# Layer 0's expert gather carries the combine weights with the rows, and q and k are stored and loaded one batch at a time

## The chip, the cores and the metric

The kernel runs on one core of a Trainium2 chip. The metric is the device time of one execution in microseconds. Each figure given for a kernel is the median of several runs.

## What is computed

The reference is two transformer layers. Each normalises its input and adds an attention and a feed-forward part that both read the normalised input:

```python
xn = _layernorm(x)
x = x + _L0_attn_ref(xn, ...) + _L0_ffn_ref(xn, ...)
xn = _layernorm(x)
x = x + _L1_attn_ref(xn, ...) + _L1_ffn_ref(xn, ...)
```

x has 2 batches of 1024 tokens with 128 features; there are 16 heads of 8. Layer 0's attention keeps, in every row of scores, the 16 largest and sets the others to zero ahead of the softmax. Its feed-forward part is a mixture of 8 experts. Each takes 256 of 1024 source rows (the first batch's) by a list of indices, and its output is weighted and added back:

```python
gathered = x[tok]
h = gelu(einsum('ecd,edf->ecf', gathered, W1) + b1)
out_e = einsum('ecf,efd->ecd', h, W2) + b2
w = combine_weights[tok, e_ids]
out = zeros_like(x).at[tok].add(out_e * w)
```

Layer 1 has ordinary attention and a linear layer with block-quantised operands.

## The kernel before, in words

The program is five instruction streams written out by hand, one for each engine, with semaphores between them. Work within an engine runs in the order in which its stream has it.

**Attention** works in slots. One slot is one head, one batch and one half (512) of its query rows, so a layer has 64 slots; eight slots (two heads) make one turn of the loop, and `heads` writes the first turn out. Slot s of a turn has head s // 4, batch s % 4 // 2 and half s % 2 (`place`, L285). In each slot TensorE computes four score tiles of 128 x 1024 (`scores`, L1077). In layer 0 VectorE finds the 16 largest of every row by a MAX8, a MATCH_REPLACE8 and another MAX8 a tile (L895, L907, L901). One to three slots later the threshold, masks, exponentials and weighted values of the same slot follow on GpSimd, TensorE and ScalarE.

**The experts** lie inside layer 0's slots: one expert a turn, in six steps in slots 0, 1, 4, 5, 6 and 7. In slot 0 TensorE runs `gathered` (L1172) between score tiles 1 and 2: it waits for all 16 gathers and transposes the gathered rows. Between tiles 2 and 3 comes step 0 of the first expert (L1201); it waits until ScalarE has copied the transposed rows to SBUF (L710). Behind tile 3 TensorE waits for ScalarE's result of that step (L766, L767) before it goes on to slot 1.

**GpSimd's start.** Ahead of its attention stream, GpSimd gathers the combine weights (`wg`, 16 gathers of 128 rows of 8 values; 6 early ones and 10 behind the row gathers) and the normalised rows (`xg`, in the memory of E; 16 gathers of 128 rows of 128 values from `xn_d`, L465), waits for the weights, copies each expert's column to `wcol` (L471), clears `ffn_out` (L472), drains, and then computes what is left of v after its first and after its second bf16 part (L477), in two rounds of one subtraction for each batch. ScalarE casts these parts (`value_part`, L698): the first ones early, the second and third after the copies of the gathered rows (L710). They all stand before ScalarE's attention stream. Layer 0 uses v's three parts for the values that were not chosen.

**SyncE** issues all other transfers. The normalised rows go to `xn_d` in DRAM (L403). q and k, split in three bf16 parts each, go to DRAM as well (`store_parts`, L333: for each batch three stores of q and one of k) and come back in the layout the heads need (`load_unit`, L347: one load of q and three of k for one head and batch, called a unit here). `load_heads` (L364) loads four units for the first turn. In layer 1 `copy_up` (L358) then copies part of each unit to the upper partitions, from which half of the score matmuls read; TensorE's first score of layer 1 waits for the first unit's copies.

Of the kernel before, what the change touches and what calls it, by code (L numbers as in the profile page):

```python
# [24 lines left out]
F32 = mybir.dt.float32  # L25
# [7 lines left out]
P = 128  # L33
# [22 lines left out]
EARLY_WEIGHTS = 6  # L56
# [16 lines left out]
def build(nc, a, out):  # L73
    with ExitStack() as ctx:
# [13 lines left out]
        xn_d = dram("xn_d", [SRC, D], F32)  # L88
# [87 lines left out]
        xg = E_lo[:, 0:CCH * D].rearrange("p (j d) -> p j d", d=D)  # L176
# [9 lines left out]
        wg = sb("wg", [P, CCH, EXPERTS])  # L186
# [50 lines left out]
        s_wg = sem("s_wg")  # L237
# [71 lines left out]
        def _(sp):  # L309
# [23 lines left out]
            def store_parts(l):  # L333

                for b in range(BATCH):
                    cols = slice(b * SEQ, (b + 1) * SEQ)

                    sp.wait_ge(s_ph[l], 4 * (b + 1))
                    sp.wait_ge(s_p2[l], 4 * (b + 1))
                    for i in range(PARTS):  # L340
                        sp.dma_start(q_d[l][:, i, :, cols], parts[0][:, i, cols]).then_inc(s_qkd[b][l], 16)
                    sp.dma_start(k_d[l].rearrange("c p t -> p c t")[:, :, cols], parts[1][:, :, cols]) \
                        .then_inc(s_qkd[b][l], 16)
# [20 lines left out]
            def load_heads(l):  # L364
                for k in range(PAIR):
                    for b in range(BATCH):
                        if k == 0:
                            sp.wait_ge(s_qkd[b][l], N_STORE)
                        load_unit(l, k, k, b)
# [31 lines left out]
            load_w2(0)  # L401
            sp.wait_ge(s_xn[0], TILES)
            sp.dma_start(xn_d.rearrange("(t p) d -> p t d", p=P), xn[:, 0:SRC // P, :]).then_inc(s_xnd, 16)  # L403
            sp.wait_ge(s_pad, 3 * PAIR * BATCH)
            store_parts(0)
# [3 lines left out]
            store_parts(1)  # L409
# [11 lines left out]
        def _(pool):  # L421
# [40 lines left out]
            for j in range(EARLY_WEIGHTS):  # L462
                gather(j, wg, a["L0_ffn_combine_weights"], s_wg)
            pool.wait_ge(s_xnd, 16)
            for j in range(CCH):  # L465
                gather(j, xg, xn_d, s_xg)
            for j in range(EARLY_WEIGHTS, CCH):
                gather(j, wg, a["L0_ffn_combine_weights"], s_wg)
            pool.wait_ge(s_wg, 16 * CCH)
            for e in range(EXPERTS):  # L470
                pool.tensor_copy(wcol[:, 2 * e:2 * e + 2], wg[:, 2 * e:2 * e + 2, e])  # L471
            pool.memset(ffn_out, 0.0)  # L472
            pool.drain()
            for i in range(PARTS - 1):
                for b in range(BATCH):
                    pool.wait_ge(s_Vpart, 2 * i + b + 1)
                    pool.tensor_tensor(v_left[b], v_of[b] if i == 0 else v_left[b], Vpart[b][:, :, :, i, 0:HD],  # L477
                                       ALU.subtract).then_inc(s_Vleft, 1)

# [172 lines left out]
        def _(act):  # L652
# [53 lines left out]
            for b in range(BATCH):  # L706
                value_part(0, b)
            act.wait_ge(s_gT, 1)
            for c in range(NCH):
                act.copy(gT[:, c * CH:(c + 1) * CH], (ring + [pv])[c][:, :]).then_inc(s_gTc, 1)  # L710
            for i in range(1, PARTS):
                for b in range(BATCH):
                    value_part(i, b)

            def attention(l):
# [5 lines left out]
                def exps(i, par, kc):  # L721
                    wait(act, (s_A if l == 0 else s_D)[l], KC * i + kc + 1)
                    if kc == 0 and (not isinstance(i, int) or i >= 2):

                        wait(act, s_pv[l], i - 1)
                    act.activation(E[:, par, kc, :], ring[kc % 3][:, :], ACT.Exp).then_inc(s_E[l], 1)  # L726
# [308 lines left out]
        def _(pe):  # L1035
# [40 lines left out]
            def attention(l):  # L1076
# [95 lines left out]
                def gathered():  # L1172
# [3 lines left out]
                    for c in range(NCH):  # L1176
                        for k in range(QT):
                            n = pe.transpose((ring + [pv])[c][:, k * P:(k + 1) * P], xg[:, QT * c + k, :], ident[:, :])
# [195 lines left out]
```

## Time and profile before

| | us |
|---|---|
| median of 3 runs | 1587.59 |
| lowest, highest run | 1585.73, 1590.05 |
| profiled execution | 1587.38 |
| its span, first to last instruction | 1585.6 |
| busy TensorE, VectorE, ScalarE, GpSimd | 1361.6, 1285.3, 1084.6, 831.2 |

In the rows further down, PE is TensorE (matmuls), DVE VectorE, ACT ScalarE, POOL GpSimd, SP SyncE; a q behind the name means the engine's sequencer, which issues transfers. A row of a timeline has the start in us from the span's start, the duration, engine, line, operation, what is written from what, the shapes, and the count where equal neighbours are merged; in brackets stands the idle time of the engine just before, and what ended it. "issue" means that the profile shows nothing that the engine waited for. An issue to landing line has the shortest, median and longest time of the transfers of one tensor, in us.

### The profile page before, as it was taken

What the parts mean: (1) busy time and instruction counts of PE and PEld (TensorE: products, weight loads), DVE (VectorE), ACT (ScalarE), POOL (GpSimd) and SP (SyncE); (2) the same over time, 40 slices, a digit from 0 to 9 for tenths busy, and PEclk for the clock granted to TensorE, in tenths of its full rate; (3) what the DMA queues carried; (4) which work ended last, traced back from release to release, by engine and by line L of the source; (5) the groups of instructions that cost most, each with busy time, mean ns of one, the idle gap of its engine ahead of it and who ended that gap; (6) DMA issues with size and microseconds to landing.
All of it is one profiled execution on the core that took longest, in us unless ns stands there. A gap on an engine that the chain in (4) does not pass through costs nothing.

```text
span 1585.6 us, 34188 instructions
## 1 busy us (share of the span) xinstructions
PE 1361.6 (86%) x9254; PEld 573.3 (36%) x9254; DVE 1285.3 (81%) x1604; ACT 1084.6 (68%) x2188; POOL 831.2 (52%) x2231
## 2 busy tenths in 40 slices
PE   5179988898899898898898898974689999999997
PEld 2124334334344343333333333332133333333333
DVE  7399999799899899899899899815697777777772
ACT  4257776686686686677677687643367777777775
POOL 6657677577677678577668678630132211122220
PEclk9579999899999999999999999997699999999999
DMA  4300000000000000000000000002111111111100
GB/s 106 101 0 23 9 19 20 11 16 23 10 15 23 11 15 23 11 15 18 16 15 16 18 16 1 1 1 92 45 31 39 38 37 37 37 37 37 37 12 27
DMA packets 31880, 42.00 MB, mean 26 GB/s; under 512 B 5185, under 2 KB 15585, under 8 KB 31714
## 3 DMA queue, kind: packets, MB, share of 16 engines
q1 hardware_dynamic: 30690, 38.91, 8.1%
q0 software_dynamic: 1024, 1.12, 0.4%
q8 instruction: 75, 1.23, 0.3%
q14 instruction: 91, 0.75, 0.2%
HBM read 25.86 MB, written 7.86 MB: 21 GB/s over the span
## 4 chain that ended last, share of the span: by engine, by line
PE 62%; issue 13%; ACT 12%; POOL 7%; POOLq 3%; DVE 2%; DVEq 0%; ACTq 0%
PE ring L1120 14%; PE pv L1143 14%; PE pv L1152 6%; PE S L1089 5%; ACT E L726 5%; PE ring L1130 4%; PE ring L1127 4%; PE S L1095 3%; ACT u L719 3%; PE pv L1166 2%; POOL u L567 2%; PE S L1096 2%; PE ring L1214 2%; ACT ot L743 1%; PE ring L1108 1%
## 5 line engine op out<-in xcount | busy, mean ns | idle before, releaser
L726 ACT ACTIVATE E<-ring 128x512 f32<-128x512 f32 x1024 | 579.4, 611 | 209.4 <-PE ring L1130 179.6
L1120 PE MATMUL ring<-Qop,Kop 99*128 99x512 bf16 x1024 | 381.3, 393 | 58.8 <-ACT Qop L732 27.7
L897 DVE TENSOR_REDUCE rowmax<-S 128x1 f32<-128x1024 f32 x256 | 310.5, 1217 | 126.3 <-PE S L1091 126.3
L895 DVE MAX8 top<-S 128x8 f32<-128x1024 f32 x256 | 313.1, 1223 | 88.4 <-PE S L1096 88.3
L567 POOL TENSOR_SCALAR u<-u 128x512 bf16<-128x512 bf16 x512 | 305.1, 614 | 131.3 <-PE ring L1130 130.0
L719 ACT ACTIVATE u<-ring 128x512 bf16<-128x512 f32 x512 | 308.0, 603 | 37.3 <-PE ring L1120 37.1
L907 DVE MATCH_REPLACE8 R<-top,S 128x1024 f32<-128x1024 f32 x256 | 310.5, 1213 | 0.0
L901 DVE MAX8 top<-R 128x8 f32<-128x1024 f32 x256 | 309.1, 1208 | 0.0
L1143 PE MATMUL pv<-E,Vst 128*32 128x512 f32 x2048 | 277.9, 615 | 0.8 <-ACT E L726 0.7
L1120 PEld LDWEIGHTS ring<-Qop,Kop 99*128 99x128 bf16 x1024 | 100.0, 102 | 354.1 <-ACT E L726 188.9
L1127 PE MATMUL ring<-Qop,second 102*128 102x512 bf16 x512 | 201.3, 393 | 0.2
L1130 PE MATMUL ring<-u,neg_ident 128*128 128x512 bf16 x512 | 201.1, 393 | 0.0
L539 POOL TENSOR_SCALAR sub<-rowmax 128x4 f32<-128x4 f32 x64 | 20.1, 314 | 289.7 <-DVE rowmax L897 289.7
L1152 PE MATMUL pv<-fold,ot 128*128 128x9 f32 x1024 | 130.6, 255 | 24.3 <-ACT ot L743 24.3
L1152 PEld LDWEIGHTS pv<-fold,ot 128*128 128x128 f32 x1024 | 126.3, 193 | 56.5 <-ACT ot L743 53.1
L1095 PE MATMUL S<-Kop,Qop 72*128 72x512 bf16 x256 | 101.3, 396 | 51.7 <-ACT qr L767 17.9
L1089 PE MATMUL S<-Kop,Qop 64*128 64x512 bf16 x256 | 101.1, 396 | 22.9 <-DMA u<-Kop 19.7
L732 ACT CAST Qop<-ring 6x512 bf16<-6x512 f32 (+1 forms) x128 | 74.0, 578 | 63.6 <-PE ring L1108 62.4
L743 ACT COPY ot<-pv 128x512 f32<-128x512 f32 x128 | 76.2, 595 | 50.8 <-PE pv L1143 50.8
L1091 PE MATMUL S<-u 64*128 64x512 bf16 x256 | 101.2, 396 | 0.0
L1096 PE MATMUL S<-Kop,Qop 72*128 72x512 bf16 x256 | 100.3, 392 | 0.0
L1127 PEld LDWEIGHTS ring<-Qop,second 102*128 102x128 bf16 x512 | 56.2, 110 | 52.4 <-ACT u L719 6.9
(190 smaller groups left out, 1421.1 us busy)
## 6 DMA issues: line engine op xcount, KB each, us to landing
Qop<-q_d SPq DMA_DIRECT2D x64, 144.0 KB
Kop<-k_d SPq DMA_DIRECT2D x192, 48.0 KB
yT<-in_L_ffn_W_dram SPq DMA_DIRECT2D x16, 256.0 KB, 3.6
u<-Qop SPq DMA_DIRECT2D x32, 128.0 KB, 2.3
q_d<-parts_q SPq DMA_DIRECT2D x12, 256.0 KB, 3.3
k_d<-parts_k SPq DMA_DIRECT2D x4, 768.0 KB, 5.6
u<-Kop SPq DMA_DIRECT2D x32, 64.0 KB, 2.0
out_dram<-x_sb SPq DMA_DIRECT2D x4, 256.0 KB, 2.7
```

The source lines that it names most:

```text
L567: pool.tensor_scalar(u[:, par, kc, :], u[:, par, kc, :], 1.0, 0.0, ALU.min, ALU.max).then_inc(s_ones[l], 1)
L719: act.activation(u[:, par, kc, :], ring[kc % 3][:, :], ACT.Relu, scale=-STEEP).then_inc(s_mask[l], 1)
L726: act.activation(E[:, par, kc, :], ring[kc % 3][:, :], ACT.Exp).then_inc(s_E[l], 1)
L895: dve.max(top[:, par, t, 0:8], S[t % 2][:, :]).then_inc(s_m1[l], 1)
L897: dve.tensor_reduce(rowmax[:, par, t:t + 1], S[t % 2][:, :], AX_X, ALU.max).then_inc(s_m2[l], 1)
L901: dve.max(top[:, par, t, 8:16], R[:, t % 2, :]).then_inc(s_m2[l], 1)
L907: dve.match_replace(R[:, t % 2, :], top[:, par, t, 0:8], S[t % 2][:, :], LOW).then_inc(s_mr[l], 1)
L1120: pe.matmul(ring[kc % 3][:, :], Kop[k][b][0:KROWS, kc * P:(kc + 1) * P], Qop[k][b][0:KROWS, half * CH:(half + 1) * CH], start=True, stop=True,
L1127: pe.matmul(ring[kc % 3][:, :], second[0:XROWS, :], Qop[k][b][0:XROWS, half * CH:(half + 1) * CH], start=False, stop=False, skip_group_che ...
L1130: pe.matmul(ring[kc % 3][:, :], neg_ident[:, :], u[:, par, kc, :], start=False, stop=True, skip_group_check=True).then_inc(s_A[l], 1)
L1143: m = pe.matmul(pv[32 * j:32 * j + 32, :], Vst[b][:, kc, :], E[:, par, kc, :], start=(kc < 4), stop=(kc >= 4), skip_group_check=True)
L1152: m = pe.matmul(pv[:, t * VW:(t + 1) * VW], ot[:, t * P:(t + 1) * P], fold[:, :], start=True, stop=True)
```

## The change

`xn_d` gets 8 more columns. SyncE copies the combine weights into these, DRAM to DRAM, behind the first expert's weights, and stores the normalised rows in the other 128. So one gather of 136 values brings a row with its weights, and `wg` with its 16 gathers is gone. On GpSimd the copies to `wcol` move behind the subtractions, and signal a new semaphore, for which ScalarE waits ahead of the first exponential (it overwrites the gathered rows). ScalarE casts v's second parts ahead of the copies of the gathered rows, the third ones behind them as before. SyncE stores batch 0's parts (now k first, then q), waits for them, loads both units of batch 0, and only then does the same for batch 1; this holds for both layers.

```diff
...
 FFC = FF // P
 SRC = SEQ
 CCH = EXPERTS * CAP // P
-EARLY_WEIGHTS = 6
 BLOCK = 32
 NB = D // BLOCK
 LN_EPS = 1e-5
...
             return nc.dram_tensor(name, shape, dt, kind="Internal").ap()
 
 
-        xn_d = dram("xn_d", [SRC, D], F32)
+        xn_d = dram("xn_d", [SRC, D + EXPERTS], F32)
         q_d = [dram(f"q_d{l}", [HEADS, PARTS, HD, TOK], BF16) for l in range(2)]
         k_d = [dram(f"k_d{l}", [PARTS, D, TOK], BF16) for l in range(2)]
 
...
 
         E_lo = E[:, 0, :, :].rearrange("p k n -> p (k n)")
         E_hi = E[:, 1, :, :].rearrange("p k n -> p (k n)")
-        xg = E_lo[:, 0:CCH * D].rearrange("p (j d) -> p j d", d=D)
+        xg = E_lo[:, 0:CCH * (D + EXPERTS)].rearrange("p (j d) -> p j d", d=D + EXPERTS)
         iota_i = E_hi[:, 4 * FF:4 * FF + SRC].bitcast(I32)
         W1b = yT[:, 0, :]
         W2b = yT[:, 1, :].rearrange("p (c d) -> p c d", c=FFC)
...
         ffn_out = wout[:, 0:SRC]
         out_e = sb("out_e", [P, 2, D])
         at_w = sb("at_w", [P, 2])
-        wg = sb("wg", [P, CCH, EXPERTS])
         wcol = sb("wcol", [P, CCH])
         b1_sb = sb("b1_sb", [P, EXPERTS * FFC])
         b1_raw = sb("b1_raw", [EXPERTS * FFC, P])
...
         s_up = [[sem(f"up{k}{b}") for b in range(BATCH)] for k in range(PAIR)]
         s_xnd = sem("s_xnd")
         s_xg = sem("s_xg")
-        s_wg = sem("s_wg")
+        s_wcol = sem("s_wcol")
+        s_cwd = sem("s_cwd")
         s_idx = sem("s_idx")
         s_gT = sem("s_gT")
         s_gTc = sem("s_gTc")
...
             n += load(b1_raw[:, :], a["L0_ffn_b1"].rearrange("e (c p) -> (e c) p", p=P))
             assert n * 16 == N_LOADED, n
 
-            def store_parts(l):
-
-                for b in range(BATCH):
-                    cols = slice(b * SEQ, (b + 1) * SEQ)
-
-                    sp.wait_ge(s_ph[l], 4 * (b + 1))
-                    sp.wait_ge(s_p2[l], 4 * (b + 1))
-                    for i in range(PARTS):
-                        sp.dma_start(q_d[l][:, i, :, cols], parts[0][:, i, cols]).then_inc(s_qkd[b][l], 16)
-                    sp.dma_start(k_d[l].rearrange("c p t -> p c t")[:, :, cols], parts[1][:, :, cols]) \
-                        .then_inc(s_qkd[b][l], 16)
+            def store_parts(l, b):
+
+                cols = slice(b * SEQ, (b + 1) * SEQ)
+
+                sp.wait_ge(s_ph[l], 4 * (b + 1))
+                sp.wait_ge(s_p2[l], 4 * (b + 1))
+                sp.dma_start(k_d[l].rearrange("c p t -> p c t")[:, :, cols], parts[1][:, :, cols]) \
+                    .then_inc(s_qkd[b][l], 16)
+                for i in range(PARTS):
+                    sp.dma_start(q_d[l][:, i, :, cols], parts[0][:, i, cols]).then_inc(s_qkd[b][l], 16)
 
             N_STORE = 16 * (PARTS + 1)
 
...
                 sp.dma_start(Kup[k][b][64:128, :], Kop[k][b][0:64, CH:SEQ]).then_inc(s_up[k][b], 16)
 
             def load_heads(l):
-                for k in range(PAIR):
-                    for b in range(BATCH):
-                        if k == 0:
-                            sp.wait_ge(s_qkd[b][l], N_STORE)
+                for b in range(BATCH):
+                    store_parts(l, b)
+                    sp.wait_ge(s_qkd[b][l], N_STORE)
+                    for k in range(PAIR):
                         load_unit(l, k, k, b)
                 if l == 1:
                     for k in range(PAIR):
...
 
             load_w1(0)
             load_w2(0)
+            sp.dma_start(xn_d[:, D:D + EXPERTS], a["L0_ffn_combine_weights"]).then_inc(s_cwd, 16)
             sp.wait_ge(s_xn[0], TILES)
-            sp.dma_start(xn_d.rearrange("(t p) d -> p t d", p=P), xn[:, 0:SRC // P, :]).then_inc(s_xnd, 16)
+            sp.dma_start(xn_d.rearrange("(t p) d -> p t d", p=P)[:, :, 0:D], xn[:, 0:SRC // P, :]).then_inc(s_xnd, 16)
             sp.wait_ge(s_pad, 3 * PAIR * BATCH)
-            store_parts(0)
 
 
             load_heads(0)
-            store_parts(1)
             load_heads(1)
 
             for c in range(NCH):
...
                     .then_inc(done, 16)
 
             pool.wait_ge(s_w, N_LOADED)
-            for j in range(EARLY_WEIGHTS):
-                gather(j, wg, a["L0_ffn_combine_weights"], s_wg)
             pool.wait_ge(s_xnd, 16)
+            pool.wait_ge(s_cwd, 16)
             for j in range(CCH):
                 gather(j, xg, xn_d, s_xg)
-            for j in range(EARLY_WEIGHTS, CCH):
-                gather(j, wg, a["L0_ffn_combine_weights"], s_wg)
-            pool.wait_ge(s_wg, 16 * CCH)
-            for e in range(EXPERTS):
-                pool.tensor_copy(wcol[:, 2 * e:2 * e + 2], wg[:, 2 * e:2 * e + 2, e])
             pool.memset(ffn_out, 0.0)
             pool.drain()
             for i in range(PARTS - 1):
...
                     pool.wait_ge(s_Vpart, 2 * i + b + 1)
                     pool.tensor_tensor(v_left[b], v_of[b] if i == 0 else v_left[b], Vpart[b][:, :, :, i, 0:HD],
                                        ALU.subtract).then_inc(s_Vleft, 1)
+            pool.wait_ge(s_xg, 16 * CCH)
+            for e in range(EXPERTS):
+                m = pool.tensor_copy(wcol[:, 2 * e:2 * e + 2], xg[:, 2 * e:2 * e + 2, D + e])
+            m.then_inc(s_wcol, 1)
 
             def curve(g, f2):
 
...
             act.wait_ge(s_xnd, 16)
             for b in range(BATCH):
                 value_part(0, b)
+            for b in range(BATCH):
+                value_part(1, b)
             act.wait_ge(s_gT, 1)
             for c in range(NCH):
                 act.copy(gT[:, c * CH:(c + 1) * CH], (ring + [pv])[c][:, :]).then_inc(s_gTc, 1)
-            for i in range(1, PARTS):
-                for b in range(BATCH):
-                    value_part(i, b)
+            for b in range(BATCH):
+                value_part(2, b)
 
             def attention(l):
                 def masks(i, par, kc):
...
 
                 def exps(i, par, kc):
                     wait(act, (s_A if l == 0 else s_D)[l], KC * i + kc + 1)
+                    if l == 0 and kc == 0 and isinstance(i, int) and i == 0:
+                        act.wait_ge(s_wcol, 1)
                     if kc == 0 and (not isinstance(i, int) or i >= 2):
 
                         wait(act, s_pv[l], i - 1)
...
                     pe.wait_ge(s_xg, 16 * CCH)
                     for c in range(NCH):
                         for k in range(QT):
-                            n = pe.transpose((ring + [pv])[c][:, k * P:(k + 1) * P], xg[:, QT * c + k, :], ident[:, :])
+                            n = pe.transpose((ring + [pv])[c][:, k * P:(k + 1) * P], xg[:, QT * c + k, 0:D], ident[:, :])
                     n.then_inc(s_gT, 1)
 
                 def expert(g, m, i):
```

## Rows read from the trace of the kernel before

**Rows 1.** The wait groups, 100 to 1000 us: busy, mean ns | idle before, releaser.

```profile
L895 DVE MAX8 top<-S 128x8 f32<-128x1024 f32 x240 | 293.5, 1223 | 60.4 <-PE S L1096 60.3
```

**Rows 2.** VectorE's timeline, 0 to 135 us: start, us, instruction, idle before.

```profile
54.64 1.23 DVE L895 MAX8 top<-S 128x8 f32<-128x1024 f32 x1 [10.06 <-PE S L1096]
...
60.57 1.22 DVE L895 MAX8 top<-S 128x8 f32<-128x1024 f32 x1
...
66.35 1.21 DVE L907 MATCH_REPLACE8 R<-top,S 128x1024 f32<-128x1024 f32 x1
...
81.56 1.23 DVE L895 MAX8 top<-S 128x8 f32<-128x1024 f32 x1 [14.00 <-PE S L1096]
```

**Rows 3.** TensorE's timeline, 30 to 130 us.

```profile
53.59 0.58 PE L1095 MATMUL S<-Kop,Qop 72*128 72x512 bf16 x1 [14.52 <-DMA Kop<-k_d]
...
55.25 2.76 PE L1178 MATMUL ring<-ident,E 128*128 128x128 f32 x12
...
58.66 0.63 PE L1095 MATMUL S<-Kop,Qop 72*128 72x512 bf16 x1
...
61.01 1.13 PE L1201 MATMUL ring<-xnT,yT 128*128 128x256 f32 x4 [1.49 <-ACT xnT L710]
...
80.49 0.61 PE L1095 MATMUL S<-Kop,Qop 72*128 72x512 bf16 x1 [17.92 <-ACT qr L767]
...
89.78 1.91 PE L1201 MATMUL ring<-xnT,yT 128*128 128x256 f32 x4
```

**Rows 4.** ScalarE's timeline, 30 to 160 us.

```profile
58.90 1.56 ACT L710 COPY xnT<-ring 128x512 f32<-128x512 f32 x3 [15.72 <-PE pv L1178]
...
71.28 1.22 ACT L702 CAST x<-hot 128x1024 bf16<-128x1024 f32 x1 [10.32 <-POOL hot L477]
...
77.77 1.23 ACT L702 CAST xn<-hot 128x1024 bf16<-128x1024 f32 x1 [0.93 <-POOL hot L477]
```

**Rows 5.** GpSimd's timeline, 0 to 140 us.

```profile
26.68 1.29 POOL L458 DMA_INDIRECT E<-xn_d,idx  x1 [0.30 <-issue]
...
46.74 0.94 POOL L458 DMA_INDIRECT E<-xn_d,idx  x1 [0.30 <-issue]
...
59.23 0.94 POOL L458 DMA_INDIRECT wg<-ffn_combine_weights_dram,idx  x1 [0.30 <-issue]
...
64.37 1.03 POOL L471 COPY wcol<-wg 128x2 f32<-128x2 f32 x8 [4.19 <-DMA wg<-ffn_combine_weights_dram,idx]
...
65.34 0.94 POOL L472 MEMSET wout<- 128x1024 f32 x1
...
69.05 2.19 POOL L477 TENSOR_TENSOR hot<-v_sb,x 128x1024 f32<-128x1024 f32 x1 [2.77 <-issue]
```

**Rows 6.** SyncE's waits, whole span: total us, times, longest.

```profile
SPq L403 <- DVE xn L869: 7.9, 1, 7.9
```

**Rows 7.** The weight gathers (tile wg), issue to landing.

```profile
DMA to landing us min/median/max: 2.2/3.4/5.1
```

**Rows 8.** The k stores (tensor k_d), issue to landing, both layers.

```profile
DMA to landing us min/median/max: 4.7/5.6/7.0
```

**Rows 9.** SyncE's timeline, layer 0 (first row) and layer 1.

```profile
35.93 0.77 SPq L342 DMA_DIRECT2D k_d<-parts_k  x1
...
1089.48 1.94 SPq L341 DMA_DIRECT2D q_d<-parts_q  x3
...
1096.63 1.84 SPq L341 DMA_DIRECT2D q_d<-parts_q  x3
...
1104.23 0.71 SPq L352 DMA_DIRECT2D Qop<-q_d  x1
...
1107.21 0.71 SPq L352 DMA_DIRECT2D Qop<-q_d  x1
...
1119.79 0.46 SPq L361 DMA_DIRECT2D u<-Qop  x1
```

**Rows 10.** TensorE's timeline, 1045 to 1145 us.

```profile
1120.75 0.58 PE L1089 MATMUL S<-Kop,Qop 64*128 64x512 bf16 x1 [19.74 <-DMA u<-Kop]
```

## The prediction

> **What bounds the kernel now.** I read the wait groups first. Between 100 and 1000 us each of the 240 row tiles of layer 0 costs VectorE a MAX8, a MATCH_REPLACE8 and another MAX8, 1.2 us each; the idle time ahead of the first of them is 60.4 us in 240, or 0.25 us a tile [rows 1]. So once layer 0's attention is under way, VectorE sets the pace: four tiles make a slot, about 14.6 us, and whatever starts the stream earlier ends the layer earlier by as much.
>
> So I looked next at how that stream starts. In VectorE's timeline the tiles of slot 0 run from 54.64 us without a hole to 67.56 (66.35 + 1.21), and then it stands still for 14.0 us until slot 1's first scores, at 81.56 [rows 2]. TensorE's timeline has the same hole: its scores of slot 1 begin at 80.49 after 17.92 us of waiting for ScalarE's qr, the first expert's activations [rows 3]. ScalarE in turn computes these only after four casts of v's second and third parts, which sit between 71.28 and 79.0, each waiting for a subtraction of GpSimd [rows 4]. GpSimd begins these subtractions at 69.05, because its queue holds 32 gathers in front: xn rows from 26.68 to 47.7, then ten more weight gathers to 60.2, 4.19 us of waiting for the last one's data, eight copies and a memset, and 2.77 us behind the drain that no instruction explains [rows 5]. That is the chain that decides when slot 1 starts. The attention's own operands are not on it: slot 0's first scores started at 53.59, when the k loads had landed [rows 3].
>
> **The gathers.** Out of GpSimd's queue go 16 weight gathers. The six early ones ran in time that the new kernel spends waiting for xn's store, so I price them at nothing: the row gathers began at 26.68 right behind them, and for a store still under way GpSimd would have waited. The row gathers keep their 21.0 us (26.68 to 46.74 + 0.94); a gather of 32-byte rows and one of 512-byte rows both take 0.94 to 0.95 [rows 5], so 544 bytes should too. The ten late ones (47.7 to 60.2, 12.5 us), the 4.19 us of waiting and the 1.0 us of copies leave the path; the copies move behind the subtractions. Memset and drain stay: 47.7 + 0.94 = 48.6, and with the drain's tail of 2.77 the first subtraction starts at D = 51.4 in place of 69.05. That tail is the unknown here. Its lower bound is nothing (D = 48.6). Its upper bound is a drain that also waits for the gathers just issued: the last weight gather, issued at 59.23, was in by 64.37, 5.1 us later, the longest landing of that kind [rows 5, 7]; counted from 46.74 that gives 51.8, and with the whole interval from 64.37 to 69.05 behind it, 56.5. I keep 2.77, since the row shows it after the landings were over.
>
> The new copy of the weights into xn_d's last columns is one SP issue behind the expert weights, and SP then waits 7.9 us for the layer norm before the xn store [rows 6]. Its bounds are nothing, if it is in by then, and otherwise up to a weight gather's 5.1 us [rows 7] on the gathers' start; I take nothing, because of those empty 7.9 us. Writing xn with a gap between rows I also take at nothing.
>
> **The casts ahead of the row copies.** Two subtractions of 2.2 us [rows 5] and one cast of 1.2 behind them put the end of ScalarE's second cast at D + 5.6 = 57.0. Of the four copies of gathered rows three took 1.56 us [rows 4], so all take 2.1, and they now stand behind these casts: 57.0 to 59.1. The rows are ready for them: the last row gather lands by 46.74 + 5.1 = 51.8, and TensorE's transposes took 3.4 us (55.25 to 58.66 [rows 3]), so 55.3. Then come the expert's four matmuls, 1.13 us in slot 0 and 1.91 in slot 1 [rows 3], of which I take the longer, and slot 0's tile 3, whose scores reach VectorE some 1.0 us after they start (53.59 to 54.64 [rows 2, 3]): VectorE has tile 3 at 62.0, and with 3.5 us a tile (60.57 to 67.56 are two [rows 2]) slot 1 at 65.5. The other branch, third casts and then the expert's activations, follows the old distance of 12.5 us from the first subtraction to slot 1 (69.05 to 81.56): D + 12.5 = 63.9, which is earlier. So 65.5 stands, against 81.56: **16.1 us earlier**. With D = 48.6 the copies wait for the transposes instead and slot 1 starts at 63.8 (17.7 us); with D = 56.5 the same working gives 70.6 (11.0 us).
>
> ScalarE's added wait for the weight columns stands ahead of the first exponential. Behind it are all later masks and exponentials, for which TensorE and VectorE would wait; but the columns are ready at 51.4 + 4 x 2.2 + 1.0 = 61.2, before slot 1 starts, and that exponential comes later in slot 1. The cover is over 4 us; it costs nothing.
>
> **Stores and loads batch by batch, layer 0.** The k store, now first, moves the same bytes. It was issued at 35.93 and took at most 7.0 us to land [rows 8, 9]: 42.9. SP now waits there, where before it issued the second batch's stores. The first unit's loads then start at 42.9 with no stores ahead of them. Four units landed in layer 1 between 1104.23 and 1119.79 [rows 9], or 3.9 us each, so the first is in at about 42.9 + 2.2 + 3.9 = 49.0 rather than 53.6 (2.2 is the quickest landing of a weight gather, which stands for getting going [rows 7]). Slot 0's first two tiles come 4.6 us sooner, but tile 2 still waits for the gathered rows (55.3), so this gain is swallowed; nothing is added to the sum. The second batch's stores queue behind two units: issued from about 49, in by 57, its loads in by 63 and 67. Slot 2 needs them one slot after slot 1, at about 80. The cover is over 15 us.
>
> **The same in layer 1.** Here nothing else fills the time: TensorE's first score waits 19.74 us for the upper copies of q and k [rows 10], and these are issued after all four units. Before: both stores, then four units back to back behind them, in by 1119.79. Now: first store from 1089.48, by the second's 7.6 us (1096.63 to 1104.23 [rows 9]) in by 1097.1; two units' issues at 2.98 us (1104.23 to 1107.21) put the second store at 1103.1 and in at 1110.7; two more units need 7.8 us, and 0 to 2.2 to get going: 1118.5 to 1120.7. If the second store has to wait in the queue until the first two units are through (1097.1 + 2.2 + 7.8 = 1107.1), add 4.0: up to 1124.7. So the bounds are 1.3 us gained and 4.9 us lost; I take **0.5 us lost**, near the case in which the stores slip past the loads on queues that these leave free.
>
> **Sum.** Against the profiled execution's own time: 1587.38 - 16.1 + 0.5 = 1571.8; that execution lies 0.2 us below the median of the runs, so I give 1571.8 for the median too.
>
> **Rivals.**
> (a) The drain waits for the gathers to land. For it: its tail is the longest unexplained piece of GpSimd's start [rows 5], and the new kernel puts it straight behind the last gather. Against it: before, the data were in when it began. Price: D = 56.5, 11.0 us gained, time 1576.9.
> (b) The layer-1 waits are paid in full. For it: each store took 7.6 us to be in, and now two such stretches and two units stand in a row with an idle TensorE behind [rows 9, 10]. Against it: the old order also drained the queue one unit at a time. Price: 4.9 us in place of 0.5, time 1576.2. The Trainium skill, DMA: Bandwidth & Descriptors, Anatomy of one DMA, gives each DMA a fixed cost of about 2.0 us, most of it the receipt for the last byte. By that, an estimate from this page, two added waits make 4.0 us and the time 1575.3. The quickest landing of a gather, 2.2 us [rows 7], agrees with it; no row of before shows what a further wait costs.
> (c) The wider gather is slower, and the kernel with it. A row of 544 bytes might be fetched as two pieces, and a gather's pitch of 1.25 us double. 16 of them then end 20 us later, D = 71.4, slot 1 at about 85.5, 3.9 us later than now; with layer 1's 0.5, 1591.8. It decides from 1.0 us more per gather on. Against it: 32 and 512 bytes cost the same [rows 5].
> (d) The start is absorbed: slots after the first are held by something that didn't move, for instance TensorE, and the time stays near 1587. Against it: only 0.25 us of idle a tile in the long stretch [rows 1].
>
> **How the numbers follow.** The forecast (D between 48.6 and 53, layer 1 within 2 us) has 0.62, spanning 1569 to 1575; (a) 0.18, (b) 0.10, (c) 0.05, (d) 0.05. (a) and (b) together would be 1581.3. I let the range run from 1568.0 (shortest drain, layer 1's best bound) to 1579.0, which leaves out (c), (d) and the end of (a) with (b). About 0.3%, 4.8 us, is what a measurement of this kernel can tell from no change. Faster beyond that are the forecast, (a) and (b): 0.90; (d) is the same, 0.05; (c) is slower, 0.05.
>
> **What would show it.** In the changed profile: 16 row gathers, still about 0.95 us each; the first subtraction near 51.4; ScalarE's two casts of second parts ahead of the row copies; VectorE's hole ahead of slot 1 nearly gone, and slot 1 near 65.5; from there on every time of layer 0 about 16 us earlier; TensorE's wait for the upper copies of layer 1 again near 20 us. A first subtraction past 55 speaks for (a); a longer wait of TensorE for the upper copies, for (b); gathers over 2 us, for (c). The prediction is wrong if slot 1 comes early and the end of layer 0 doesn't.

## The result, and the profile after

The new kernel takes 1575.39 us (median of 6 runs, 1572.88 to 1578.15) against 1587.74 for the one before (6 runs, 1583.70 to 1590.05): a ratio of 0.9927 [0.991, 0.9943], or 12.3 us less. The forecast was 1571.8 in a range of 1568.0 to 1579.0. The profiled execution took 1575.13 us, its span is 1573.3 (1585.6 before).

I read the chain of work that ended last first, from the store of xn to slot 1 (start, duration, piece; "issue" is time for which the profile names no cause):

```profile
22.79 3.38 DMA xn_d<-xn
...
47.62 0.95 POOL E L455
48.56 0.97 POOL wout L463
49.53 4.14 issue
53.67 4.39 POOL hot L468 x2
58.05 0.02 issue
58.08 1.23 ACT xn L697
59.31 1.93 ACT xnT L707 x4
61.23 0.04 issue
61.28 2.07 PE ring L1199 x4
63.35 0.43 PE S L1093
63.78 0.44 PE S L1094
64.22 0.02 issue
64.24 0.04 DVE top L893
```

It is the chain that the prediction wrote down, link by link: gathers, memset, the piece behind the drain, two subtractions, ScalarE's second cast, the row copies, the expert's matmuls, tile 3, VectorE. One link is much longer than expected: behind the memset stand 4.14 us, where the kernel before had 2.77 [rows 5]. GpSimd's timeline of the new kernel shows the ends of that stretch:

```profile
27.05 1.28 POOL L455 DMA_INDIRECT E<-xn_d,idx  x1 [8.52 <-DMA xn_d<-xn]
28.63 1.46 POOL L455 DMA_INDIRECT E<-xn_d,idx  x1 [0.30 <-issue]
30.40 0.95 POOL L455 DMA_INDIRECT E<-xn_d,idx  x1 [0.30 <-issue]
...
47.62 0.95 POOL L455 DMA_INDIRECT E<-xn_d,idx  x1 [0.30 <-issue]
...
53.67 2.21 POOL L468 TENSOR_TENSOR hot<-v_sb,x 128x1024 f32<-128x1024 f32 x1 [4.14 <-issue]
```

VectorE's timeline answers to [rows 2]: slot 0's tiles now have holes, but the 14.00 us ahead of slot 1 are gone.

```profile
48.77 1.23 DVE L893 MAX8 top<-S 128x8 f32<-128x1024 f32 x1 [5.23 <-PE S L1094]
...
57.14 1.23 DVE L893 MAX8 top<-S 128x8 f32<-128x1024 f32 x1 [2.35 <-PE S L1094]
...
64.24 1.23 DVE L893 MAX8 top<-S 128x8 f32<-128x1024 f32 x1 [3.55 <-PE S L1094]
...
67.71 1.23 DVE L893 MAX8 top<-S 128x8 f32<-128x1024 f32 x1
```

Slot 1 starts at 67.71, so 13.85 us earlier than before. TensorE's timeline of the new kernel answers to [rows 3] and [rows 10]; the first row is the wait for the gathered rows, the second the wait for the expert's activations, the third that for layer 1's upper copies.

```profile
53.00 2.79 PE L1176 MATMUL ring<-ident,E 128*128 128x128 f32 x12 [3.42 <-DMA E<-xn_d,idx]
...
65.14 0.61 PE L1093 MATMUL S<-Kop,Qop 72*128 72x512 bf16 x1 [0.94 <-ACT qr L765]
...
1109.11 0.58 PE L1087 MATMUL S<-Kop,Qop 64*128 64x512 bf16 x1 [22.04 <-DMA u<-Kop]
```

Layer 1's wait grew from 19.74 [rows 10] to 22.04 us. SyncE's timeline there (compare [rows 9]) shows the new order: store, wait, two units, store, wait, two units, upper copies.

```profile
1075.54 0.39 SPq L338 DMA_DIRECT2D k_d<-parts_k  x1
...
1082.26 0.83 SPq L350 DMA_DIRECT2D Qop<-q_d  x1
...
1088.48 0.40 SPq L338 DMA_DIRECT2D k_d<-parts_k  x1
...
1097.12 0.81 SPq L350 DMA_DIRECT2D Qop<-q_d  x1
...
1103.23 0.56 SPq L359 DMA_DIRECT2D u<-Qop  x1
1103.83 0.59 SPq L360 DMA_DIRECT2D u<-Kop  x1
...
1108.05 0.46 SPq L359 DMA_DIRECT2D u<-Qop  x1
```

The first two of these copies serve the first unit. The last row is a copy of the fourth unit, for which SyncE waits until that unit is in.

**Where the time went.** I cut each execution at four marks: slot 1's first MAX8; the transposes of layer 0's attention output, which end its loop; layer 1's first store of q or k; and layer 1's first score.

| stretch | before, us | after, us | gained |
|---|---|---|---|
| start to slot 1 | 81.56 | 67.71 | 13.85 |
| slot 1 to the end of the loop | 972.05 | 972.45 | -0.40 |
| end of the loop to layer 1's first store | 35.87 | 35.38 | 0.49 |
| first store to first score of layer 1 | 31.27 | 33.57 | -2.30 |
| first score to the end | 464.85 | 464.19 | 0.66 |
| span | 1585.6 | 1573.3 | 12.3 |

So the start brought 13.85 us, layer 1's stretch from first store to first score took 2.30 back, and the three other stretches differ by less than 0.7 us each. VectorE still sets the pace of layer 0: its wait group between 100 and 1000 us is that of [rows 1] within 1.4 us of idle time in 240 tiles.

```profile
L893 DVE MAX8 top<-S 128x8 f32<-128x1024 f32 x240 | 294.6, 1227 | 61.8 <-PE S L1094 61.7
```

### The profile page after: what moved, and what is told of

It is laid out like the page before. It is cut to its first block, busy times and chain, and to the rows that moved or that the text cites. A ratio compares the mean times of both kernels' runs of the same rounds, so it can differ in the third digit from the quotient of the medians.

```text
span 1573.3 us, 34175 instructions
## 1 busy us (share of the span) xinstructions
PE 1364.2 (87%) x9254; PEld 574.6 (37%) x9254; DVE 1285.7 (82%) x1604; ACT 1084.6 (69%) x2188; POOL 813.3 (52%) x2215
## 4 chain that ended last, share of the span: by engine, by line
PE 65%; ACT 13%; issue 12%; POOL 4%; DVE 3%; POOLq 2%; DMA 0%; DVEq 0%; ACTq 0%
PE ring L1118 15%; PE pv L1141 14%; PE pv L1150 7%; ACT E L724 5%; PE S L1087 5%; PE ring L1125 5%; PE ring L1128 4%; PE S L1093 3%; ACT u L715 3%; PE pv L1164 3%; PE S L1094 3%; PE ring L1212 2%; POOL u L562 2%; ACT ot L741 2%; ACT Qop L730 1%
```

## The experiments

Each is an edit of the new kernel, or of a part of it. Each ratio is against the kernel before on the same chip, where its median lay between 1587.7 and 1590.3 us; so kernels are compared by ratio, not by time. The times of one kernel spread over several us from run to run (section on the hardware), so for pieces of a few us I go by the marks, which come from one profiled execution of each kernel. The first two columns of this table repeat within 1.2 us between kernels that share the code in question; the loop and the end do not.

| run | slot 1, us | first store to first score | slot 1 to loop's end | first score to end | span |
|---|---|---|---|---|---|
| before | 81.56 | 31.27 | 972.05 | 464.85 | 1585.6 |
| after | 67.71 | 33.57 | 972.45 | 464.19 | 1573.3 |
| e1_gather_alone | 70.74 | 31.75 | 976.71 | 464.30 | 1578.6 |
| e2_batch_alone | 80.14 | 34.43 | 972.89 | 464.89 | 1587.4 |
| e3_layer1_old | 68.57 | 31.29 | 966.74 | 464.73 | 1567.2 |
| e4_memset_ahead | 64.44 | 33.30 | 979.25 | 464.26 | 1576.6 |
| e5_upper_early | 68.09 | 16.38 | 973.12 | 467.66 | 1560.6 |
| e6_casts_undone | 67.58 | 33.54 | 969.29 | 469.38 | 1575.5 |
| e8_both | 64.60 | 16.05 | 969.75 | 467.73 | 1553.5 |
| e10_no_batch | 67.81 | 31.66 | 979.02 | 464.49 | 1578.9 |

### Which part carries the gain

e1_gather_alone keeps the wide gather and the moved copies to wcol; stores, loads and casts stand as before:

```diff
...
-            for b in range(BATCH):
-                value_part(1, b)
             act.wait_ge(s_gT, 1)
...
             sp.wait_ge(s_pad, 3 * PAIR * BATCH)
+            store_parts(0)
...
             load_heads(0)
+            store_parts(1)
             load_heads(1)
...
```

> The kernel before with the merged gather alone: rows and weights in one gather, the weight columns copied behind the subtractions; ScalarE's order and the order of stores and loads stay as before. Theory (GpSimd's queue sets slot 1, the rest adds little): the first subtraction starts near 53.7 us as in the changed kernel, but the second casts now stand behind the row copies (these end near 61), so the chain of casts and subtractions ends near 67.8 and VectorE's slot 1 starts near 70.5 (81.56 before); layer 1 as before with TensorE waiting 19.7 us. Time about 11 us under before, 1576 to 1578. Rival (early loads and the cast order carry the gain): less than 6 us under before.

Measured: 1579.23 us, ratio 0.9929 [0.9905, 0.9953]; slot 1 at 70.74. The gather alone brings slot 1 10.8 us forward, and its ratio cannot be told from that of the whole change.

e2_batch_alone is the other half: the gathers, the copies to wcol and the casts as before, only SyncE's new order kept. Of its edit against the new kernel, GpSimd's part:

```diff
...
             pool.wait_ge(s_w, N_LOADED)
+            for j in range(EARLY_WEIGHTS):
+                gather(j, wg, a["L0_ffn_combine_weights"], s_wg)
             pool.wait_ge(s_xnd, 16)
-            pool.wait_ge(s_cwd, 16)
             for j in range(CCH):
                 gather(j, xg, xn_d, s_xg)
+            for j in range(EARLY_WEIGHTS, CCH):
+                gather(j, wg, a["L0_ffn_combine_weights"], s_wg)
+            pool.wait_ge(s_wg, 16 * CCH)
...
```

> The kernel before with only the stores and loads batch by batch, in both layers. Theory: slot 0's first scores come near 47.7 instead of 53.6, slot 1 stays at 81.5 because GpSimd's chain is untouched, and layer 1's first score comes 2 to 3 us later than before against the same layer's first store: time 2 to 3 us over before, 1589 to 1591. Rival (earlier loads help layer 0 by as much as the first scores move): 3 us under before or better.

Measured: 1593.37 us, ratio 1.0025 [1.0004, 1.0046]: a little slower. The loads do come early (VectorE has its first tile at 49.02 instead of 54.64), but slot 1 is still held by the subtractions, which begin at 67.62 (slot 1 at 80.14, behind a hole of 15.69 us); layer 1 loses 3.2 us from first store to first score.

### What casts and early loads add

e6_casts_undone is the new kernel with the second parts' casts back behind the row copies; e10_no_batch has gather and casts, but the old order of stores and loads in both layers (the lines of e1's diff on SyncE).

```diff
...
-            for b in range(BATCH):
-                value_part(1, b)
             act.wait_ge(s_gT, 1)
...
-            for b in range(BATCH):
-                value_part(2, b)
+            for i in range(1, PARTS):
+                for b in range(BATCH):
+                    value_part(i, b)
...
```

> The changed kernel with ScalarE's old order: all second and third casts behind the copies of the gathered rows. Theory: the copies then start when the transposes end (near 56.5), tile 3 of slot 0 reaches VectorE near 61.6 instead of 64.2, but the casts and the expert's activations end near 67, so slot 1 starts near 68.1 against 67.7: the cast order is worth 0.4 us, the time stays at 1575 to 1577. Rival (the cast order carries a main part of the gain): slot 1 at 71 or later and 3 us more.

> The changed kernel without the batch-by-batch stores and loads, in both layers; gather and casts stay. Theory: slot 0's first scores come at 54 to 55 again, the transposes end near 59.6, slot 1 starts near 68.5 (67.7), so early loads in layer 0 are worth about 1 us; layer 1's wait goes back to 19.7 us, 2.3 us better. Net about 1.5 us under the changed kernel, 1574. Rival (early loads in layer 0 matter): slot 1 at 71 or later, 1577 or more.

Measured: 1577.66 us (0.9924 [0.99, 0.9948]), slot 1 at 67.58, and 1577.30 us (0.9924 [0.9899, 0.9948]), slot 1 at 67.81. Both land where the new kernel does (67.71). So either of the two saves the 3 us that e1 lacks, and the second then adds nothing. Of the 2.3 us that e10 was expected to win in layer 1 its marks show 1.9 (31.66 against 33.57); its time, 1577.30 where 1574 was expected, shows none, with a loop of 979.02 us. ScalarE's timeline of e1 shows why:

```profile
59.29 1.56 ACT L708 COPY xnT<-ring 128x512 f32<-128x512 f32 x3 [16.63 <-PE pv L1178]
60.73 0.62 ACT L708 COPY xnT<-pv 128x512 f32<-128x512 f32 x1
61.20 1.26 ACT L700 CAST x<-hot 128x1024 bf16<-128x1024 f32 x1
62.31 1.24 ACT L700 CAST xn<-hot 128x1024 bf16<-128x1024 f32 x1
64.78 1.23 ACT L700 CAST x<-hot 128x1024 bf16<-128x1024 f32 x1 [1.23 <-POOL hot L471]
```

In e1 the copies wait for transposes that stand behind late first scores (54.59), and the second casts wait behind the copies, though their subtraction was done at 56.26. With early loads the transposes start at 52.55 (e6), which shifts copies and casts forward; with early casts (e10) the order no longer matters.

### Layer 1

e3_layer1_old gives layer 1 the old order, both stores and then four units, and leaves layer 0 alone:

```diff
...
+                    for b in range(BATCH):
+                        store_parts(l, b)
                     for k in range(PAIR):
-                        load_unit(l, k, k, b)
+                        for b in range(BATCH):
+                            if k == 0:
+                                sp.wait_ge(s_qkd[b][l], N_STORE)
+                            load_unit(l, k, k, b)
...
```

> The changed kernel with layer 1 back in the old order (both stores, then four units); layer 0 stays batch by batch. Theory: TensorE's wait for the upper copies in layer 1 goes from 22.0 back to about 19.7 us, and the time falls by 2 to 3 us to about 1572.5 to 1573.5. Rival (layer 1's order costs nothing, the missing 3 to 4 us of the prediction went in layer 0): within 1 us of the changed kernel, 1575.

Measured: first store to first score 31.29 us, which is the kernel before's 31.27; 1576.06 us, ratio 0.9917 [0.9889, 0.9946]. e1 and e10, with the old order, have 31.75 and 31.66; after, e2, e4 and e6, with the new one, 33.30 to 34.43. That the new order costs layer 1 some 2.3 us is shown by these marks. The times alone do not resolve it: e3 was expected at 1572.5 to 1573.5 us, and its ratio cannot be told from the new kernel's 0.9927.

e5_upper_early tries another order in layer 1: of each batch first the first head's unit and at once its upper copies, and the second head's units last.

```diff
...
-                    for k in range(PAIR):
-                        load_unit(l, k, k, b)
+                    if l == 0:
+                        for k in range(PAIR):
+                            load_unit(l, k, k, b)
+                    else:
+                        load_unit(l, 0, 0, b)
+                        copy_up(0, 0, b)
                 if l == 1:
-                    for k in range(PAIR):
-                        for b in range(BATCH):
-                            copy_up(0, k, b)
+                    for b in range(BATCH):
+                        load_unit(l, 1, 1, b)
+                    for b in range(BATCH):
+                        copy_up(0, 1, b)
...
```

> The changed kernel, but in layer 1 the upper copies of the first head's batch 0 are issued as soon as that unit is in, ahead of the second batch's stores; then the first head's batch 1 with its copies, and the second head's two units last. Layer 0 unchanged. Theory (TensorE waits only for the first unit's copies, everything else issued ahead of them is delay): the first score comes about 16 to 17 us after layer 1's first store instead of 33.6, slot 2 (batch 1) waits a few us at most, and the time falls by 12 to 15 us against the changed kernel, to about 1560 to 1563. Rival (the second batch arrives so much later that slot 2 gives it all back): less than 3 us under the changed kernel.

Measured: 1563.93 us (5 runs), ratio 0.9845 [0.9818, 0.9873], against 0.9927 of the new kernel: the only single edit that gains clearly beyond it. SyncE's timeline of e5, then TensorE's:

```profile
1083.16 0.82 SPq L350 DMA_DIRECT2D Qop<-q_d  x1
...
1090.12 0.56 SPq L359 DMA_DIRECT2D u<-Qop  x1
1090.73 0.59 SPq L360 DMA_DIRECT2D u<-Kop  x1
```

```profile
1092.94 0.58 PE L1092 MATMUL S<-Kop,Qop 64*128 64x512 bf16 x1 [4.85 <-DMA u<-Kop]
...
1107.50 0.58 PE L1092 MATMUL S<-Kop,Qop 64*128 64x512 bf16 x1 [3.34 <-DMA u<-Kop]
```

The first unit's second copy is issued at 1090.73, and TensorE is released by it at 1092.94: 2.21 us. In the new kernel the same copy is issued at 1103.83 and TensorE starts at 1109.11: 5.28 us, with the loads of batch 1 issued ahead of it and not all in before 1108.05. The kernel before has the same wait: its copy was issued at 1113.78, and TensorE started at 1120.75 [rows 10], 6.97 us later. The first score comes 16.38 us after the first store instead of 33.57. Of these 17.2 us a later wait of 3.34 us for the next upper copies gives some back (1107.50); first score to end is 3.5 us longer.

### What the drain costs

e4_memset_ahead puts GpSimd's memset and drain ahead of the gathers, where it waits for xn's store anyway; nothing but the gathers' issue is then ahead of the subtractions.

```diff
...
             pool.wait_ge(s_w, N_LOADED)
+            pool.memset(ffn_out, 0.0)
+            pool.drain()
             pool.wait_ge(s_xnd, 16)
...
-            pool.memset(ffn_out, 0.0)
-            pool.drain()
...
```

> The changed kernel with the clearing of ffn_out and its drain ahead of the gathers, where GpSimd waits anyway. Theory 1 (the drain behind the gathers is what takes 4.1 us): the first subtraction starts right behind the last gather, near 48.7; the transposes of the gathered rows (56.4) then limit, slot 1 starts near 65 in place of 67.7, and the time falls by about 2.5 us to 1573. Theory 2 (GpSimd is still busy with the gathers after its marks, and any next instruction waits): the first subtraction stays at 52 to 54 and the time at 1575. Theory 3 (the memset is slow, wherever it stands): the tail of 4 us shows ahead of the gathers and is hidden there, the rest as in theory 1.

Measured: the first subtraction at 48.54, straight behind the last gather, and slot 1 at 64.44, 3.3 us before the new kernel's:

```profile
47.56 0.95 POOL L455 DMA_INDIRECT E<-xn_d,idx  x1 [0.30 <-issue]
48.54 2.21 POOL L468 TENSOR_TENSOR hot<-v_sb,x 128x1024 f32<-128x1024 f32 x1
```

The time, 1578.83 us (0.9924 [0.9896, 0.9952]), shows none of the 3.3 us: the profiled execution's loop was 979.25 us long, and the interval is 4.4 us to each side.

Four more kernels, each run once, take memset, drain and the gathers' landing apart; only their starts are read (e7 took 1573.73 us, e9 1574.05, e11 1577.18, and e12 1592.71 with a loop of 982.30). The landing is read from TensorE, whose transposes start when the last gather is in. e7_drain_behind is e4 with a drain, and no memset, behind the gathers. e9_landed_first waits for the gathers by semaphore ahead of that drain. e11_wait_alone is e9 without the drain. e12_memset_landed is the new kernel with the wait ahead of memset and drain.

```diff
...
                 gather(j, xg, xn_d, s_xg)
+            pool.wait_ge(s_xg, 16 * CCH)
             pool.memset(ffn_out, 0.0)
             pool.drain()
...
```

> The memset and a drain stand ahead of the gathers, and a second drain alone stands behind them; nothing else differs from the new kernel, whose last gather started at 47.62 us and whose first subtraction at 53.67. Theory (the drain waits until the gathers have landed, and needs some 0.7 us more): the first subtraction again 0.6 to 0.8 us after TensorE is released by the last gather, near 53.7, though no memset is there. Rival 1 (the drain has a fixed tail of 2.77 us and waits for nothing): 47.6 + 0.95 + 2.77 = 51.3. Rival 2 (the memset was what took the time): 48.6, right behind the last gather.

> As the run before, but GpSimd first waits, by semaphore, until all 16 gathers have landed, and nothing is drained behind the gathers; the only drain stands behind the memset ahead of the first gather. Theory (what the drain costs is the landing and 0.7 us of its own): the first subtraction at the landing itself, 52.6 to 53.4, so at most 0.3 us after TensorE is released by the last gather. Rival (a fixed 2.77 us follows gathers whatever is done): 55.8 or later.

> Memset and drain ahead of the gathers, nothing drained behind them: GpSimd only waits by semaphore until all 16 gathers have landed, then subtracts. The run with a drain behind this wait started its first subtraction 1.35 us after TensorE was released by the last gather (54.85 against 53.50). Theory (the drain costs the landing and 0.7 us of its own): 0.6 to 0.7 us after TensorE's release. Rival (the wait for the gathers alone costs all of the 1.35 us): 1.3 us after it. Second rival (a fixed tail of 2.77 us follows gathers): 2.8 us.

> The new kernel with one wait more: GpSimd waits until the gathers have landed, and only then clears ffn_out and drains, as in the kernel before. Theory (memset and drain overlap with the gathers' landing in the new kernel, and have a tail of their own once nothing is in flight): the memset starts 0.0 to 0.7 us after TensorE is released by the last gather, takes 0.95, and the first subtraction comes 2.77 us behind it, so near 53.3 + 0.4 + 0.95 + 2.77 = 57.4, and slot 1 near 71. Rival (the 2.77 us in the kernel before were the last gathers' remains, not the memset's): the first subtraction 0.7 us behind the memset, near 55.3.

One sentence of e9's expectation is wrong about its kernel: a drain did stand behind the wait. The kernel that it describes is e11. GpSimd's timelines of e7, e9, e11 and e12, in this order:

```profile
53.55 2.21 POOL L469 TENSOR_TENSOR hot<-v_sb,x 128x1024 f32<-128x1024 f32 x1 [5.58 <-issue]
```

```profile
54.85 2.22 POOL L470 TENSOR_TENSOR hot<-v_sb,x 128x1024 f32<-128x1024 f32 x1 [6.44 <-issue]
```

```profile
53.09 2.22 POOL L469 TENSOR_TENSOR hot<-v_sb,x 128x1024 f32<-128x1024 f32 x1 [4.71 <-DMA E<-xn_d,idx]
```

```profile
53.62 0.95 POOL L464 MEMSET wout<- 128x1024 f32 x1 [4.78 <-DMA E<-xn_d,idx]
56.04 2.20 POOL L469 TENSOR_TENSOR hot<-v_sb,x 128x1024 f32<-128x1024 f32 x1 [1.47 <-issue]
```

and TensorE's first transposes in e7, e9 and e11:

```profile
52.89 2.79 PE L1177 MATMUL ring<-ident,E 128*128 128x128 f32 x12 [1.84 <-DMA E<-xn_d,idx]
```

```profile
53.50 2.80 PE L1178 MATMUL ring<-ident,E 128*128 128x128 f32 x12 [2.44 <-DMA E<-xn_d,idx]
```

```profile
53.15 2.79 PE L1177 MATMUL ring<-ident,E 128*128 128x128 f32 x12 [1.36 <-DMA E<-xn_d,idx]
```

| behind the gathers | last gather in | first subtraction | behind it |
|---|---|---|---|
| after: memset, drain | 53.00 | 53.67 | 0.67 |
| e6: memset, drain | 52.55 | 53.21 | 0.66 |
| e5: memset, drain | 53.39 | 54.05 | 0.66 |
| e3: memset, drain | 53.87 | 54.53 | 0.66 |
| e7: drain | 52.89 | 53.55 | 0.66 |
| e9: wait, drain | 53.50 | 54.85 | 1.35 |
| e11: wait | 53.15 | 53.09 | -0.06 |
| e12: wait, memset, drain | 53.70 | 56.04 | 2.34 |
| e4: nothing | 53.28 | 48.54 | -4.74 |

With gathers under way the drain lets go 0.66 or 0.67 us after the last one is in, wherever that falls (52.55 to 53.87) and with or without a memset. Counted from the end of the last gather's instruction, the same five runs give 5.09 to 5.76 us, so it is not a fixed time behind the instructions. The drain waits for the gathers to land: both rivals of e7 (a fixed tail, 51.3; the memset, 48.6) fall. A semaphore wait lets go at the landing itself (e11). Behind landed gathers a drain costs 1.35 us (e9), with a memset ahead of it 1.47 behind that memset (e12), half of the 2.77 that the theory gave e12. That part of it fell; slot 1 came at 70.06 there, where 71 was expected. Why the kernel before shows 2.77 [rows 5], and e2 again 2.77 with the same code, is open; there eight small copies stand ahead of the memset, and taking these away was not tried.

### Both edits together

e8_both is e4's edit and e5's in one kernel.

> Both edits that look like gains on the changed kernel: the clearing of ffn_out with its drain ahead of the gathers, and layer 1's early upper copies. Theory: slot 1 near 64.5, layer 1's first score 16 to 17 us after its first store; both gains add, 15 to 18 us under the changed kernel, 1557 to 1560, up to 6 us more or less by how TensorE's granted clock falls in layer 0's loop. Rival (the start of layer 0 is given back in the loop, as the first timing of the former edit alone could be read): no better than the early upper copies alone.

Measured: 1556.82 us (6 runs), ratio 0.9802 [0.9774, 0.983], so 32 us under the kernel before on the same chip and 7.1 under e5. Slot 1 starts at 64.60 and the first score 16.05 us after the first store, as the two edits give alone. It is the best version found. In the profiled executions 3.5 of these 7.1 us are slot 1's; 3.4 more lie in a shorter loop, which the edit does not touch. So that it came under the expected 1557 to 1560 is luck.

## Why the prediction was right, and where it missed

**The bound.** That slot 1's start decides layer 0 held: slot 1 came 13.85 us earlier, the loop behind it is 0.4 us longer, and its end came 13.45 earlier (1053.61 to 1040.16). The experiments agree: over the eight kernels whose slot 1 starts between 64 and 71 us the loop takes 973.3 us on average, over the two in which it starts at 80 or later 972.5. Rival (d), an absorbed start, is out for this change.

**The gathers.** Their number and length came as forecast, 0.94 to 0.95 us for 544 bytes as for 512 (three of them took 1.43 to 1.46). Rival (c) is out. But the last one started at 47.62, not 46.74: the first began 0.37 later, released by xn's store rather than by the early weight gathers, and one more long gather did the rest. I had priced both at nothing; they cost 0.9 us.

**The drain: the step that missed.** I kept 2.77 us behind the memset because the row showed it after all landings were over. In the new place the drain waits for the gathers, the mechanism of rival (a), and the piece is 4.14 us, 1.4 more. The rival's price was too high in turn: it put 4.68 us behind an assumed landing at 51.8, where the new kernel shows 0.67 behind a landing at 53.00. Together D is 53.67 instead of 51.4, 2.3 us late.

**From D to slot 1.** This working held almost to the tenth: with D = 53.67 it gives 59.3 for the second cast's end (measured 59.31), 61.4 for the copies (61.23), 64.3 for tile 3 and 67.8 for slot 1 (64.24, 67.71). So the whole shortfall of the start, 13.85 against 16.1, is D's. What I had not seen is that casts and early loads replace each other: I had called the early loads swallowed, and without the casts' move they would have brought the 3 us themselves (e6). The wait for the weight columns cost nothing, as forecast: the copies ended at 63.36, before slot 1.

**Layer 1.** 0.5 us lost was taken, 2.3 came, within the bounds of -1.3 and 4.9. The first store was in after 6.72 us (1075.54 to 1082.26) where I had taken 7.6. The second was issued 12.94 after the first (13.6 taken) and in after 8.64 (7.6 taken), so the last loads start at 21.6 us against 21.2: nearly right. What was too small is the loading of the last two units. I had 3.9 us for each and 0 to 2.2 to get going, so 7.8 to 10.0; the last unit was in by 1108.05, 10.9 us after 1097.12. A single unit alone in e5 took 6.96 us (1083.16 to 1090.12), so the getting going that I had sized at 0 to 2.2 us measures 3.1 in both. TensorE's first score followed the last unit after 1.06 us, as before (0.96, 1119.79 to 1120.75). What I had not seen in either kernel is that TensorE's first score need not wait for the last unit: it needs only the first unit's copies, and these stand behind the loads of other units (e5). Rival (b)'s mechanism, a second store that waits behind the first units, is there at 1.9 us (8.64 against 6.72) of its 4.0; in e5, where no unit is still loading when the second store is issued, it was in after 6.64 (1091.43 to 1098.07). By the Trainium skill, DMA: Bandwidth & Descriptors, Anatomy of one DMA, two added waits at about 2.0 us of fixed cost each gave the estimate of 4.0 us; the 2.3 measured is less. That the time by it, 1575.3, falls on the measured 1575.39 is chance: it has 1.7 us too much in layer 1 and lacks D's 2.25, and the two nearly cancel. That section of the Trainium skill tells of the DMAs that GpSimd issues; SyncE's copy with nothing ahead of it in e5 is near its figure, 2.21 us from issue to the reader's start, and the same copy took 5.28 in the new kernel.

**The sum.** 1587.38 - 13.85 + 2.30 = 1575.83, less 0.75 us of small differences in the other stretches (0.49 + 0.66 - 0.40), is 1575.08; measured 1575.13. The forecast of 1571.8 lies 3.3 under it: 2.25 from D and 1.8 from layer 1, less those 0.75. The sign and the size of the main term came from the right chain.

**What the range owes to luck.** The forecast's own case asked for D of 53 at most and a time of 1569 to 1575; D was 53.67 and the median 1575.39, just outside both. The range held because it also took in the rivals (a) and (b), whose prices of 1576.9 and 1576.2 lie nearer to the measured time than the forecast's 1571.8. Neither came as priced: it was a smaller piece of each mechanism, and 0.75 us of unforecast gain beside them.

## What to carry to other kernels

A drain on GpSimd belongs ahead of its gathers, not behind them: behind them it turned into a wait for their landing, even though the work that follows does not read the gathered data (3.3 us of slot 1's start here). Where loads are read at once, order the queue by the first reader: one unit and its dependent copy first, everything else later; here that brought 12.7 us of span on top of the change's 12.3. And when several edits relieve one chain, try each alone: two of these three did the same work.

## What the runs showed of the hardware that was not expected

**Half-clock stretches make the times jump.** Layer 1 after its first score is bound by TensorE, with 445 of its 464 us busy, and no edit touches it except e5's order, which e8 shares. It took 464.2 us in the new kernel and 469.4 in e6, for the same 2880 matmuls. The windows of the new kernel and of e6 over this stretch (start and end, length, busy time and count of PE, PEld, DVE, ACT, POOL, then the granted TensorE clock, DMA share, GB/s):

```profile
1109.11:1573.30 464.19, 445.03 (x2880) 172.05 (x2880) 329.24 (x336) 345.79 (x716) 92.79 (x415) 0.98 0.12 33
```

```profile
1106.12:1575.50 469.38, 450.29 (x2880) 173.33 (x2880) 329.25 (x336) 346.16 (x716) 92.95 (x415) 0.97 0.12 32
```

5.3 us more of busy TensorE are the 5.2 us more of time. Layer 0's loop has the same: in windows of the new kernel 200 to 300 and 300 to 400 us

```profile
200.00:300.00 100.00, 88.78 (x623) 37.10 (x620) 91.83 (x111) 69.11 (x138) 71.22 (x185) 0.95 0.04 14
300.00:400.00 100.00, 90.04 (x675) 39.04 (x674) 96.76 (x118) 75.06 (x153) 74.24 (x191) 1.00 0.05 16
```

VectorE does 4.9 us less where the granted clock averages 0.95: its idle time ahead of the first MAX8, nearly all of it for scores, is 8.2 us there and 3.2 in the next window. From 1016.34 to 1018.99 us, for example, the clock is 0.50, which is 1.2 GHz, and a matmul of 512 columns takes 0.63 us; from 1019.99 to 1021.00 it is 1.00, 2.4 GHz, and the same matmul takes 0.38. The loop's length ran from 966.7 to 979.3 us over the kernels of the table, and not by their edits: e4 and e8 have the same code in layer 0, and 979.25 and 969.75 us. Of e4's twelve runs (1570.92 to 1589.62) the three fastest, up to 1571.36, had a mean clock of 0.950 or 0.951, and the three slowest, from 1583.83 on, 0.937 to 0.942. Why a run gets more or fewer of these stretches stays open. For a step of 3 us in such a kernel the marks tell more than the times.

**A drain waits for gathers that nothing behind it reads**, to 0.66 us after the last has landed, while a semaphore wait lets go at once (e7, e11).
